# Last stage by expert-sorted tiles of tokens, sent through DRAM in two halves

## The edit

The reorganised last stage works on 128-token tiles that hold the tokens of one expert. A half is 8 tiles of tokens (`NTH`); each of its 1024 tokens appears twice, which makes 16 full tiles, and up to 7 more since each expert's last tile is partly filled: 23 tiles a half (`TILES`), 46 in all. GpSimd sends each token's normed row (with its number, first expert and two weights behind it) to its slot in DRAM with an indirect DMA of 128 rows, 16 for a half; SyncE loads the sorted rows back. TensorE turns them, multiplies by the expert's weights (chosen by a register that is read from SBUF for each tile, on TensorE and on VectorE), now with tokens on the partitions, and GpSimd sends each tile's result rows to `y_hbm` with one more indirect DMA. At the end of a half its results are loaded, two rows a token, and added. The attention ahead of it runs by halves too (key features, query features and contexts of half 0, then of half 1), with the routing of half 0 between them; `low_half(3)` falls away on GpSimd.

```diff
+TILES = 2 * NTH + E8 - 1
+TURN_LAG, DOWN_LAG = 3, 5
+SEND_AT = 5
 # psum_groups(): order of TensorE's work
-    keys += [("kf", t) for t in range(TPS)] ...
-    for b in range(B):
-        keys += [("cx", b, 0), ("cx", b, 1)]
...
+    keys += [("kf", t) for t in range(NTH)]
+    keys += [("qf", j, s) for s in range(2) for j in range(NJ)]
+    for b in range(4):
+        keys += [("cx", b, 0), ("cx", b, 1)]
...
+    keys += [("OT3", 0), ("LT", 2, 2), ("O3", 3), ("LT", 2, 3), ("y3", 0), ("v3", 2), ("OT3", 1), ("v3", 3), ("kf", 8),
+             ("y3", 1), ("kf", 9), ("kf", 10), ("LT", 3, 0), ("kf", 11), ("kf", 12), ("lg", 1, 0), ("kf", 13),
+             ("LT", 3, 1), ("kf", 14), ("kf", 15), ("lg", 1, 1)]
+    keys += [("qf", j, s) for s in (2, 3) for j in range(NJ)]
+    keys += [("rank", 0)]
+    for b in range(4, B):
+        keys += [("cx", b, 0), ("cx", b, 1)]
...
+    keys += [("OT3", 2), ("O3", B - 1), ("y3", 2), ("OT3", 3), ("y3", 3), ("LT", 3, 2), ("lg", 1, 2), ("LT", 3, 3), ("lg", 1, 3)]
 # SyncE
+            def load_rows(g):
+                sp.wait_ge(rows_sent[g], 16 * 2 * NTH)
+                for q in range(BATCHES):
+                    first, n = TPS * q, tiles_of(q)
+                    sp.dma_start(rows[g][:, first:first + n],
+                                 rows_hbm[g][P * first:P * (first + n)].rearrange("(j p) c -> p j c", p=P)).then_inc(rows_in[q], 16)
+            load_rows(0)
+            load_rows(1)
+            load_y(0)
+            store(0)
+            store(1)
+            load_y(1)
+            store(2)
+            store(3)
 # GpSimd
+            def send_row(g, k, t):
+                pool.indirect_dma_start(rows_hbm[g], bass.IndirectOffsetOnAxis(ap=slot[:, g, k, t:t + 1], axis=0),
+                                        xn_tm[:, NTH * g + t], None, ...).then_inc(rows_sent[g], 16)
+            def send_y(m):
...
+                wait(pool, emptied(("yy", m)))
+                pool.indirect_dma_start(y_hbm, bass.IndirectOffsetOnAxis(ap=y_row[:, g, n:n + 1], axis=0),
+                                        ys[:, m % 4], None, ...).then_inc(y_sent[m % 4], 16)
+            rows_ready(0)
+            for k in range(2):
+                for t in range(NTH):
+                    send_row(0, k, t)
             wait(pool, filled(("qf", NJ - 1, NS - 1)))
             lay_biases(1, b2e)
-            low_half(3)
+            for m in range(SEND_AT):
+                send_y(m)
+            rows_ready(1)
+            for i in range(NTH):
+                for k in range(2):
+                    send_row(1, k, i)
+                send_y(SEND_AT + i)
+            for m in range(SEND_AT + NTH, 2 * TILES):
+                send_y(m)
 # TensorE
+            def up(m):
...
+                expert[m] = pe.value_load(tile_index[0:1, g, n:n + 1], min_val=0, max_val=E8 - 1)
...
+                wh = W1h[:, bass.ds(expert[m], 1)].rearrange("p a f -> p (a f)")
+                wl = W1l[:, bass.ds(expert[m], 1)].rearrange("p a f -> p (a f)")
+                fills(split_matmul(p[:], gh[:, q % RING_X, x], gl[:, q % RING_X, x], wh, wl), key)
+            def turn_act(m):
...
+                pe.wait_ge(act_done, m + 1)
                 for f in range(2):
+                    ins = pe.transpose(p[:, f * P:(f + 1) * P], act_[:, m % 3, f * P:(f + 1) * P], ident[:])
+            def down(m):
...
                 for f in range(2):
+                    ins = pe.matmul(p[:, 0:P], actT[:, m % 3, f], W2[:, bass.ds(expert[m], 1), f].rearrange("p a c -> p (a c)"),
+                                    start=(f == 0), stop=(f == 1))
+            for m in range(2 * TILES + DOWN_LAG):
+                for q in gathered_at(m):
+                    gather(q)
+                if m < 2 * TILES:
+                    up(m)
+                if TURN_LAG <= m < 2 * TILES + TURN_LAG:
+                    turn_act(m - TURN_LAG)
+                if m >= DOWN_LAG:
+                    down(m - DOWN_LAG)
+                if m == RANK_AT:
+                    rank(1)
...
 # ScalarE
+            def silu(m):
+                wait(act, emptied(("h", m)))
...
+                act.activation(sil[:, m % 3], hb[:, m % 3, 0:DFF], ACT.Silu).then_inc(silu_done, 1)
+            def turned_act(m):
+                key = ("at", m)
...
+                empties(copy(actT[:, m % 3], ps(key)[:, 0:2 * P].rearrange("p (f t) -> p f t", f=2)), key)
+            def scaled_y(m):
...
+                if m >= 4:
+                    act.wait_ge(y_sent[m % 4], 16 * y_slot_uses(m - 4))
+                empties(act.activation(ys[:, m % 4], ps(key)[:, 0:P], ACT.Copy, scale=y_weight[:, g, n:n + 1]), key)
 # VectorE
+            def biased_hidden(m):
+                g, n = m // TILES, m % TILES
+                e = dve.value_load(tile_index[0:1, g, n:n + 1], min_val=0, max_val=E8 - 1)
...
+                ins = dve.tensor_tensor(hb[:, m % 3], ps(key)[:], b1[:, bass.ds(e, 1)].rearrange("p a f -> p (a f)"), ALU.add)
+            def gated_act(m):
...
+                dve.tensor_tensor(act_[:, m % 3], hb[:, m % 3, DFF:2 * DFF], sil[:, m % 3], ALU.mult).then_inc(act_done, 1)
+            def add_y(s):
+                dve.wait_ge(y_in_sem[s], 32)
...
-                    ins = dve.scalar_tensor_tensor(out=X_tm[:, t], in0=ps(key)[:, i * P:(i + 1) * P],
-                                                   scalar=cmb[:, t, e:e + 1], in1=X_tm[:, t], op0=ALU.mult, op1=ALU.add)
+                if m == 2:
+                    pick_first(1)
+                if m == 3:
+                    pick_second(1)
+                if m == 6:
+                    weigh(1)
+                if m == RANK_AT + 1:
+                    place_slots(1)
```

More of the change, by code:

```diff
@@ L52, with first_tile, tiles_of, gathered_at @@
 TURN_BACK = (1, 2, 0)
-LAG = 8
-ACTS = LAG + 2
+ROW = P + 4
+NTH = NT // 2
+TILES = 2 * NTH + E8 - 1
+SLOTS = TILES * P
+BATCHES = -(-TILES // TPS)
+TURN_LAG, DOWN_LAG = 3, 5
+RING_X = 4
+SEND_AT = 5
+EXP_AT = 4
+RANK_AT, BIAS_AT, FINISH_AT = 6, 12, 13
 EPS_LIN = 1e-15
 BIG = -3.0e38
-def expert_steps():
-    first = [(0, 0), (0, 1), (1, 0), (0, 2), (1, 1), (0, 3), (1, 2), (1, 3)]
-    return first + [(e, s) for e in range(2, E8) for s in range(NS)]
+def first_tile(batch):
+    return TILES * (batch // BATCHES) + TPS * (batch % BATCHES)
+def tiles_of(batch):
+    return min(TPS, TILES - TPS * (batch % BATCHES))
+def gathered_at(m):
+    return [q for q in range(2 * BATCHES) if max(0, first_tile(q) - 2) == m]
 def psum_groups():
@@ L259, in build @@
         W1r = at("W1r", 43280, 2, 2 * DFF)
+        before = at("before", 32800, P)
+        ones = at("ones", 43280, P)
+        lower = at("lower", 43408, E8, E8)
+        numbers = at("numbers", 43472, 24)
+        token = at("token", 43496, NT)
+        picked = at("picked", 43512, 2, NTH, E8)
+        slots = at("slots", 43640, NTH, E8)
+        both = at("both", 43704, 2, NTH, E8)
+        slot_f = at("slot_f", 43832, 2, NTH)
+        slot = at("slot", 43848, 2, 2, NTH, dtype=I32)
+        count = [at(f"count{i}", 43880 + 8 * i, E8) for i in range(5)]
+        compared = at("compared", 43920, 24, E8)
+        tile_expert = at("tile_expert", 44112, 2, 24)
+        tile_index = at("tile_index", 44160, 2, 24, dtype=I32)
+        y_row = at("y_row", 44208, 2, 24, dtype=I32)
+        y_weight = at("y_weight", 47632, 2, 24)
+        is_first = at("is_first", 47680, 24)
+        y_row_f = at("y_row_f", 47704, 24)
         routing = at("routing", 46352, 9, NT, E8)
@@ L411, in _ @@
             sp.dma_start(bg[:], a["bg"].partition_broadcast(P)).then_inc(dma["prep"], 16)
+            for g in range(2):
+                sp.dma_start(rows_hbm[g], a["pad"]).then_inc(dma["pad"], 16)
             wait(sp, filled(("kv", 0, B - 1)))
@@ L888, in key_features, with query_features @@
                 fills(split_matmul(p[:], xh[:, tokens], xl[:, tokens], wqph[:, 1], wqpl[:, 1]), key)
[L891 to L905, removed]
+            def query_features(s):
                 for j in range(NJ):
@@ L910, in _, with contexts @@
                     fills(split_matmul(p[:], wqph[:, 0, f], wqpl[:, 0, f], xh[:, t], xl[:, t]), key)
+            def contexts(b):
+                wait(pe, emptied(("v3", b // 2)))
+                for h in range(HALF):
+                    wait(pe, emptied(("kf", HALF * b + h)))
+                for i in range(2):
+                    key = ("cx", b, i)
+                    p = bank_for(key)
+                    for jj in range(2):
+                        j = 2 * i + jj
+                        for h in range(HALF):
+                            t = HALF * b + h
+                            ins = pe.matmul(p[:, jj * 129:(jj + 1) * 129], kF[:, t % NTH, j * P:(j + 1) * P], V3[:, t],
+                                            start=(h == 0), stop=(h == HALF - 1))
+                    fills(ins, key)
             def attend(b):
@@ L959, in _ @@
+            turn_normed(2, 0)
+            turn_normed(2, 1)
+            values3(0)
+            values3(1)
```

(198 more changed lines are left out.)

471 lines of the change are left out of this document (288 added, 183 removed).

## The computation

```python
# L3 attention: random-feature attention per group of 256 tokens (8 groups), 8 heads x 16
x = x + L3_attn(layernorm(x), Wqkv, Wout, bout, proj)
# L3 ffn, D=128, DFF=256, E=8, K=2
logits = einsum('bsd,de->bse', x, Wg) + bg
topk_vals, topk_idx = top_k(logits, 2);  topk_w = softmax(topk_vals)
h = einsum('bsd,edf->bsef', x, W1) + b1          # f = 512
a, g = split(h, 2)
act = silu(a) * g                                # 256
expert_out = einsum('bsef,efd->bsed', act, W2) + b2
out = einsum('bse,bsed->bsd', weights_per_expert, expert_out)   # added to x
```

## Baseline

| | |
|---|---|
| time, median of 3 | 568.8 us (566.5 to 569.3) |
| the profiled execution | 569.11 us, span 567.2 us |
| granted TensorE clock, mean | 0.982 |
| PE busy | 531.6 us (94%) |
| DVE busy | 332.5 us (59%) |
| ACT busy | 221.9 us (39%) |
| POOL busy | 159.3 us (28%) |
| chain that ended last | PE 85%, DVE 6%, ACT 5% |

### Profiler output for the unedited kernel

How to read it: one execution, slowest core, us unless ns; L and a number is a source line. 1 busy time by engine, 2 the same in 40 slices (tenths; PEclk the granted TensorE clock), 3 DMA queues, 4 the chain that set the end, 5 groups by cost and what they waited for, 6 DMA issues and landing times.

```text
span 567.2 us, 9221 instructions
## 1 busy us (share of the span) xinstructions
PE 531.6 (94%) x3538; PEld 471.2 (83%) x3538; DVE 332.5 (59%) x825; ACT 221.9 (39%) x487; POOL 159.3 (28%) x122
## 2 busy tenths in 40 slices
PE   4999999999999999969889978999899999999996
PEld 2799999966999999748777657899776888888896
DVE  5946763565467634864556883045658555555553
ACT  1750003445500024556644578702665222233212
POOL 2507775400077707223521475100110000000000
PEclk9999999999999999989977989999999999999999
DMA  9100003000000033020000000000000000000002
GB/s 309 44 16 1 1 17 124 1 1 0 1 2 1 1 111 95 20 74 1 1 1 1 1 0 2 2 1 1 0 1 1 1 1 0 2 1 2 0 2 75
DMA packets 9051, 12.99 MB, mean 23 GB/s; under 512 B 2688, under 2 KB 6912, under 8 KB 8752
## 3 DMA queue, kind: packets, MB, share of 16 engines
q1 hardware_dynamic: 7248, 11.48, 6.0%
q10 hardware_dynamic: 1696, 0.72, 0.5%
q0 software_dynamic: 64, 0.20, 0.1%
HBM read 11.35 MB, written 1.05 MB: 22 GB/s over the span
## 4 chain that ended last, share of the span: by engine, by line
PE 85%; DVE 6%; ACT 5%; issue 1%; DMA 1%; ACTq 0%; DVEq 0%
PE bank L612 19%; PE bank L982 10%; PE bank L704 7%; PE bank L706 7%; PE bank L705 7%; PE bank L575 4%; PE bank L581 3%; PE bank L675 3%; PE bank L922 3%; PE bank L956 3%; PE bank L649 3%; PE bank L559 2%; PE bank L625 2%; DVE X_tm L1653 2%; PE bank L600 2%; ACT xn_tm L1126 1%
## 5 line engine op out<-in xcount | busy, mean ns | idle before, releaser
L439 POOL TENSOR_TENSOR ring<-band,pw 128x640 f32<-128x640 f32 x54 | 85.0, 1600 | 108.9 <-PE bank L612 91.8
L612 PE MATMUL bank<-ring,G 128*128 128x128 f32 x960 | 107.5, 275 | 0.0
L612 PEld LDWEIGHTS bank<-ring,G 128*128 128x128 f32 x960 | 107.4, 192 | 0.0
L1300 ACT ACTIVATE sil<-bank,b 128x512 f32<-128x512 f32 x64 | 43.6, 688 | 84.7 <-PE bank L706 84.7
L1770 DVE SCALAR_TENSOR_TENSOR act<-bank,b,sil 128x512 f32<-128x512 f32 x64 | 47.6, 750 | 34.1 <-ACT sil L1300 34.0
L439 DVE TENSOR_TENSOR ring<-band,pw 128x640 f32<-128x640 f32 x42 | 58.5, 1427 | 12.5 <-PE bank L612 12.5
L982 PEld LDWEIGHTS bank<-W,act 128*128 128x128 f32 x512 | 60.8, 192 | 2.6 <-issue 0.5
L982 PE MATMUL bank<-W,act 128*128 128x128 f32 x512 | 61.0, 275 | 0.0
L704 PE MATMUL bank<-xl,W1h 128*128 128x512 f32 x128 | 53.1, 415 | 0.0
L1780 DVE SCALAR_TENSOR_TENSOR X_tm<-bank,routing,X_tm 128x128 f32<-128x128 f32 x128 | 36.0, 344 | 28.1 <-PE bank L982 28.1
L705 PE MATMUL bank<-xh,W1l 128*128 128x512 f32 x128 | 50.6, 395 | 0.0
(11 more groups left out here) (225 smaller groups left out, 967.8 us busy)
## 6 DMA issues: line engine op xcount, KB each, us to landing
W1r<-in_W SPq DMA_DIRECT2D x8, 256.0 KB, 2.8
band<-in_band SPq DMA_DIRECT2D x4, 480.0 KB, 7.9
band<-in_band SPq DMA_DIRECT2D x1, 1920.0 KB, 7.5
W<-in_W SPq DMA_DIRECT2D x1, 1024.0 KB, 4.9
out<-fin SPq DMA_DIRECT2D x4, 256.0 KB, 2.2
x_in<-in_x SPq DMA_DIRECT2D x2, 256.0 KB, 3.6
x_in<-in_x ACTq DMA_DIRECT2D x2, 256.0 KB, 4.0
betw<-in_betw SPq DMA_DIRECT2D x1, 512.0 KB, 3.6
```

The lines of the kernel that those rows point to most:

```text
L439: return eng.tensor_tensor(ring[:, (layer * NG + g) % RING].rearrange("p k (c w) -> p k c w", c=GC), band[:, g].unsqueeze(2).to_broadcast( ...
L612: ins = pe.matmul(p[:, i * P:(i + 1) * P], G[:, g, kh * B:kh * B + P], ring[:, (layer * NG + g) % RING, kh], start=(kh == 0), stop=(kh == ...
L1300: empties(act.activation(sil[:, n % 2, f], ps(key)[:], ACT.Silu, bias=b1[:, e, f:f + 1]), key)
```

## On the chip

Change in run time: -1.4%.

| | before | changed |
|---|---|---|
| time, median of 12 | 569.05 us (566.5 to 575.48) | 561.19 us (558.62 to 565.57) |
| ratio, 95% interval | | 0.9861 [0.9824, 0.9897] |
| span of the profiled execution | 567.2 us | 556.8 us |
| granted TensorE clock, mean | 0.982 | 0.937 |
| last stage, first gather or first up matmul | 401.0 us | 420.8 us |

A run over 1.5% above the fastest of its kernel (here the one of 575.48 us) is counted as a slow run and is left out of the ratios, here and in the experiments.

A forecast was written before the change was run, and what follows sets the result against it. TensorE was taken to bound the old last stage; the new one was paced by tiles handed between engines. Start 420 + tiles 92 + stall 8 + pipeline 7 + end 14 = 541, about 542 us, range 512 to 582.

The forecast's parts named there:

- the last stage's start: Attention by halves ahead of the last stage: bubbles make the stage start at about 420 us instead of 404.
- the pace of half 0's tiles: Last stage: every tile, of either half, estimated at 2.0 us, handed between engines by semaphores; 92 us for 46 tiles.
- the stall for half 1's rows: Last stage: half 1's sixteen sends come between eight results, rows land at about 50 us, tiles start 5 to 8 us late.
- the end: After the tiles: last send, load of results, adds, turning back and store take 14 us against 5.
- bubbles: Last attention: routing on VectorE between the halves and both layer norms bare at the end delay the last stage.
- The cost of a send: GpSimd in the last stage: 1.3 us for each send of 128 rows, 81 us in all, below the tiles.
- the 16 records of a down step: Dense last stage before: read as 16 down matmuls of 0.111 us, giving 1.26 us of TensorE work a sorted tile.
- the way to a slower kernel: GpSimd sends: 2.5 us each, so 62 take 155 us and the kernel ends at about 590 us; slower 0.14.

## Looking back

### Why the prediction was right in direction and wrong in size

The kernel was forecast at 542 us, 27 us faster, and measured at 561.2 us, 7.9 us faster (ratio 0.9861 [0.9824, 0.9897]). The direction was right, and so was the mechanism of the gain, less work on TensorE. The main cause of so small a gain: the last stage no longer keeps TensorE busy. TensorE has 57 us less work than before (474.3 us busy against 531.6 us), but the span fell by 10.4 us only. By stages: from its first matmul to the end of the span the last stage takes 136.0 us where it took 166.2 us, 30.2 us less, and it starts 19.8 us later. The largest single wait is 14.1 us in the middle of the stage, for the rows of half 1; without it the kernel took 546.8 us.

Against the forecast, the last stage's start was right in size; three terms of the sum failed: the pace of half 0's tiles, the stall for half 1's rows, and the end.

- **The attention by halves costs 15.3 us: the size was forecast rightly, the reason for the smaller part.** With the attention's new order alone, and the last stage as before, the kernel took 583.4 us against 568.1 us (1.0251 [1.0211, 1.0291]). The prediction set the last stage's start at 420 us, and it is at 420.8 us. It explained the later start by bubbles: routing on VectorE between the halves and layer norms that stand bare at the end. The kernel with the new order alone has no routing there and starts its last stage no earlier (422.1 us), so the routing costs nothing that shows. Bubbles there are, 4.7 us at the seam between the halves and more at the end, but TensorE's idle time grew by 4.0 us only in the whole execution. The other 11.1 us are the same matmuls at a lower granted clock, mostly around and after these stops (0.88 from 420 to 450 us, where it was 1.00 before). That the size came out was in part luck; the prediction also read the start before as about 404 us, where the first up matmul is at 401.0 us.
- **Half 1's rows come late: a 14.1 us wait.** The prediction named the mechanism (sixteen row sends between eight results, on one queue) and gave it 5 to 8 us of stall. This term was mis-sized. It put the first send 18 us into the stage; it went out 35 us into it. The cost of a send was not the reason: it was estimated at 1.3 us and is 0.98 + 0.30 = 1.28 us. What was missed is how late the things ahead of it are. Half 1's routing is cut up among VectorE's work for the tiles and done at 447.4 us, and the last of the five result sends that come first waits for a slow tile of half 0 until 454.2 us. With the row sends of half 1 left out the wait vanished and the kernel took 546.8 us, 14.4 us less. With the results stored by SyncE, and the routing where it was, the row sends began at 450.8 us, ran without a break, and TensorE waited 0.8 us for them: late routing alone is not enough for the wait. With the routing and the row sends moved ahead, and the same number of sends, the kernel took 550.3 us, 10.9 us less; the wait for rows was gone, but a wait of 7.1 us for ScalarE had come up, as ScalarE waited for result sends that stood behind row sends.
- **Half 0's tiles are slow.** The prediction took 2.0 us for every tile. This step failed in both directions: tiles 0 to 20 took 2.5 us each (10 us too little in the sum), tiles 21 to 45 took 1.7 us (6 us too much). In half 0 stand the routing operations, two loads of ScalarE's function table, the matmuls for the biases, and TensorE at a granted clock of 0.75 in the first 15 us. Two shares are known: with constants in place of the register loads tile 20 began 45.8 us after tile 0 and not 50.3 us, and the matmuls for the biases, which the sum left out, take 3.7 us with 1.4 us of waiting ahead of them. The shares of the routing, the table loads and the clock were not told apart. Without any row sends of half 1 the tiles 0 to 20 took 56.6 us and not 54.7 us, so the sends don't slow them. With the routing ahead of the first tile and the results stored by SyncE they took 54.3 us: moving the routing moved its cost and did not take it away.
- **The end is 19.6 us, not 14 us.** Left out of the sum: GpSimd has four sends still to issue when the last down matmul ends (4.9 us until the last is issued), and loading the results takes 6 us with its issue. With results stored by SyncE the end took 14.1 us, and the kernel 544.1 us, 17.1 us less than the changed kernel.

The sum in the span: 541 us forecast; start +1, half 0 +10, wait +6, the tiles after it -6, end +6 give about 557 us with rounding, and the span is 556.8 us. So the forecast was nearer than its terms deserve: 6 us of the misses cancelled by luck. The profiled execution took 558.6 us, 1.8 us over its span where 1 us was allowed, and it was the fastest of twelve; the median lies 2.6 us above it.

One reading of the rows was wrong too. The prediction took the 16 records of a down step, at 0.111 us each, for 16 matmuls. They are 8 matmuls with two records each, over four tiles of tokens, so one tile needs four records and not two (the changed kernel shows 184 records for the 92 down matmuls of 46 tiles). TensorE needs 1.48 us a tile, not 1.26 us. It did no harm, as the sum went by 2.0 us.

Two other explanations shrink or fall. Register loads: with constants in place of both loads of a tile the kernel took 555.3 us, 5.9 us less, 0.13 us a tile on average, and the wait for half 1's rows stayed at 14.1 us. The Trainium skill, page "DMA: Bandwidth & Descriptors", section "Latency and other measured facts", puts the floor of a `tensor_load` at about 600 ns. No run here times a single register load, so this figure is neither borne out nor refuted. The cost of a send: at 1.28 us, 62 of them take 80 us and the stage up to its last down matmul 116 us, so the total alone doesn't set the time; the way to a slower kernel that the prediction named (2.5 us a send) didn't happen. The Trainium skill, page "DMA: Bandwidth & Descriptors", section "SWDGE vs HWDGE vs iDMA", gives irregular transfers to GpSimd and plain ones to SyncE or ScalarE. That is the split of the run in which SyncE stored the results; there they were no longer put back into the order of the tokens, so its 17.1 us are what sending the results, sorted, through GpSimd's list costs here, and moving plain stores does not alone give them back.

### What to carry to other kernels

Work taken from the busiest engine is a gain only as long as something feeds it: before trusting a saving in matmuls, follow the first row of the second half through every list that it stands in (VectorE's routing, GpSimd's sends, the loads), and note what stands ahead of it in each, not only what each item costs. Splitting a stage in two to hide a sort has a price of its own, at the seam and at the end of the stage ahead; that price can be measured alone with the new order and the old last stage, and it lay less in the stops than in the lower granted clock (4.0 us and 11.1 us here). An engine that runs its list in order also holds back work that is ready: what waits for the other half should stand behind the last work of this one. A pace taken from the steady part of a loop doesn't hold for the part in which side work is laid between the tiles.

### What the runs showed of the hardware

- An indirect DMA of 128 rows of 528 or 512 bytes takes 0.98 us of GpSimd's time with 0.30 us to the next, 1.28 us from one to the next where several are ready; the two landings on the chain of waits took 2.1 and 2.4 us, the median is 2.3 us.
- The granted clock of TensorE was 0.61 in the 12.5 us in which it stood still, and the first matmuls after it were paced at 0.43 us (512 columns) where 0.23 us was usual, the lower of the two levels (1.2 GHz and 2.4 GHz). The clock was 0.82 from 362 to 384 us with the attention by halves alone, where TensorE stood 4.7 us, and 1.00 in the same stretch of the kernel before, where it never stood. Over the whole execution the same 3538 matmul records took 542.7 us there and 531.6 us in the kernel before.
- Reading a register from SBUF on two engines for each tile added 0.13 us a tile to the time, most of it in half 0 (4.5 us from tile 0 to tile 20), less where TensorE was the busiest (1.7 us from tile 21 to tile 45).
